# A graph convolution and masked attention in one kernel: VectorE's norms and the split of x dealt to other slots

## The chip, the cores and the metric

The kernel runs on one core of one Trainium2 chip. The metric is device time in microseconds (us). The kernel before takes 953.97 us, the median of three runs (951.26 to 954.11). All times inside a profile are of one profiled execution and count from its first instruction.

## The reference

Sixteen batches of 512 nodes with 256 features go through one graph layer and one attention layer with the same adjacency matrix `adj` (512 x 512). Each layer ends with a residual and a layer norm; the attention layer has a second norm inside.

```python
norm_adj = adj * deg_inv_sqrt[:, None] * deg_inv_sqrt[None, :]
x = layernorm(x + norm_adj @ (x @ W_gcn) + b_gcn)            # first norm
q, k, v = split(x @ W_qkv)                                   # 8 heads of 32
attn = softmax(where(adj == 0, -inf, q @ k.T * scale))
o = (attn @ v) @ W_proj + b_proj
o = o + layernorm(o) * gamma + beta                          # second norm
x = layernorm(x + o)                                         # third norm
```

## The kernel before

Every matrix product but the masks and attn @ v is taken in three products of rounded float parts: an operand is split in a rounded `hi` part and the remainder `lo`. So x has `x_hi` and `x_lo` (after a multiplication by the degree's root), and so have z (x aggregated over neighbours), y transposed (`yt`), q and k (`stage_hi`, `stage_lo`) and the attention's result (`ot`). ScalarE makes most `hi` parts out of PSUM, VectorE the `lo` parts and both parts of x.

The work is a software pipeline, written out by hand. `step(i)` of each engine runs 16 slots, and in slot s each engine does its share of several batches at once: the scores and row maxima of batch i, the weighting of batch i-1, the output projection with second and third norm of batch i-2 (`back`), the queries and keys of batch i+1 (`front`), and the graph layer of batch i+2 (`first`). A step with all of these is a middle step; i runs from -2 to 17. Each engine carries out its own list in order and waits at semaphores. In every slot TensorE makes two transposed score tiles (`score_t`: mask product L472, then L476 on top of it), two score tiles (`score`, L452) and then something else; VectorE masks the two score tiles and takes their row maxima (`mask_and_max`, L781), with other work before and behind; ScalarE exponentiates them (L597) and the transposed tiles (L589).

The scores have two banks: a score waits until VectorE has masked the tile two turns before. The softmax's denominators become 16 columns c per half of the heads (`c_column`, L757 to L762, in slots 1 and 9). TensorE transposes them, VectorE copies them out (`c_row_copy`, L771, slots 2 and 10), and two DMAs of 8 KB put them as rows into `q_stack` (`load_c`). The transposed scores of that half read them: for the first half at slot 12 of the same step. The second score of slot 10 uses the bank that L771 has to free.

SyncE issues all transfers, in order, on one queue: for the q and k of a batch and half of the heads, three loads of 256 KB each from `stage_hi` and `stage_lo` (`load_stack`, L284, released by VectorE's `stage_lo`, L743, in slots 7 and 8 for the first half, 13 and 0 for the second); the c rows (L269); x in halves of 256 KB into one buffer `x_raw` (`load_x`, L261, released when the half before is split and its bias is added); the results (`store`). Step 0 has its own order, because batch 0's second half of q and k comes late: `stage_lo` of slots 3 and 4.

`split_x(b, t)` (L701 x_hi, L703 x_lo) splits tile t of four; tiles 0, 1 need the first half of x and 2, 3 the second. GpSimd (POOL) makes three kinds of additions of 128x512: x plus the graph layer's bias (`add_bias`, L943, per half), y plus beta (`add_beta`, L970), and o onto that (`add_o`, L960). They are paced by VectorE and by x's loads, in GpSimd's own order.

The second norm is `ln2_stats`, `ln2_rstd`, `ln2_add` (L843, L848), the third `ln3_stats` and `ln3_finish` (L861). ScalarE computes their roots in slots 7 and 12, and SyncE's `load_x` of batch i+3 stands in step i.

## Time and profile before

| | before |
|---|---|
| timed runs | 953.97 us (951.26 to 954.11) |
| profiled execution | 953.49 us, span 951.7 us |
| TensorE busy (PE) | 871.3 us, 92% |
| VectorE (DVE) | 776.5 us, 82% |
| ScalarE (ACT) | 756.5 us, 79% |
| GpSimd (POOL) | 132.5 us, 14% |
| mean granted TensorE clock | 0.969 |

The shares are over the whole span, with the filling and draining of the pipeline. A busy TensorE is not TensorE at its peak, since its matmuls are pipelined and their ends are modelled; a start that comes late tells more than a busy share. In the profile PE is TensorE's matmuls, PEld its weight loads, SPq SyncE's queue, "<-" behind an idle time what ended it. An index of a batch is 0 to 15, and step i begins with the first masking of batch i.

### The profile page before, as it was taken

The page shows a single profiled execution, that of the slowest core. Times are in us where ns is not written, and L with a number is a line of the kernel's source. Part 1 is how long each engine was busy: PE and PEld are TensorE (multiplying, and loading weights), DVE is VectorE, ACT ScalarE, POOL GpSimd, SP SyncE. Part 2 cuts the span into 40 slices and gives each one's busy share as a digit, 9 for nine tenths or more (in the row PEclk, how much of TensorE's full clock was granted, in tenths as well). Part 3 has the DMA queues.
Part 4 walks back from the last instruction along what each step waited for, and adds up shares of the span by engine and source line. Part 5 has one row for each costly group of instructions (what it writes and reads, how often), then busy time and mean ns, then how long its engine had stood idle before and what let it go on. Part 6 is the DMA issues. An engine that isn't in the chain of part 4 may idle for free. (4 is left out here: it accounts for less than half of the span.)

```text
span 951.7 us, 15590 instructions
## 1 busy us (share of the span) xinstructions
PE 871.3 (92%) x4684; PEld 561.0 (59%) x4684; DVE 776.5 (82%) x2384; ACT 756.5 (79%) x1875; POOL 132.5 (14%) x114
## 2 busy tenths in 40 slices
PE   5777999999999999999999999999999999979782
PEld 4654656656575666656575666657565666636341
DVE  6666676888889898888989898888989888786945
ACT  4145798888889888888889898888888888889961
POOL 4101010111112021111102011111102011111111
PEclk9977899999999999999999999999999999999997
DMA  5359435273655636274655627265554626264001
GB/s 157 52 70 124 68 59 81 45 99 67 79 90 83 97 51 102 41 105 75 79 90 76 102 44 104 45 95 85 79 90 68 103 44 99 36 83 75 8 17 44
DMA packets 49188, 71.59 MB, mean 75 GB/s; under 512 B 5329, under 2 KB 23761, under 8 KB 49105
## 3 DMA queue, kind: packets, MB, share of 16 engines
q1 hardware_dynamic: 49104, 70.60, 48.3%
q8 instruction: 38, 0.62, 0.3%
q14 instruction: 46, 0.37, 0.2%
HBM read 11.27 MB, written 8.39 MB: 21 GB/s over the span
## 5 line engine op out<-in xcount | busy, mean ns | idle before, releaser
L597 ACT ACTIVATE neg_s<-neg_s,neg_max 128x512 f32<-128x512 f32 x512 | 369.7, 724 | 83.9 <-DVE neg_max L781 82.1
L781 DVE CUSTOM_DVE_ANT_0 neg_s<-ps,negmask 128x512 f32<-128x512 f32 x512 | 332.7, 685 | 60.0 <-issue 33.1
L589 ACT ACTIVATE pt<-ps 128x512 f32<-128x512 f32 x512 | 275.2, 593 | 19.7 <-PE ps L476 19.7
L476 PE MATMUL ps<-q_stack,k_stack 98*128 98x512 f32 x512 | 269.1, 583 | 9.1 <-DMA q_stack<-c_rows 9.0
L472 PE MATMUL ps<-negmask_t,ident_b 128*128 128x512 bf16 x512 | 200.1, 391 | 10.3 <-ACT pt L589 10.3
L452 PE MATMUL ps<-k_stack,q_stack 96*128 96x512 f32 x512 | 178.2, 419 | 22.8 <-DVE c_rows L771 10.8
L452 PEld LDWEIGHTS ps<-k_stack,q_stack 96*128 96x128 f32 x512 | 99.0, 194 | 63.4 <-DVE neg_max L781 18.5
L472 PEld LDWEIGHTS ps<-negmask_t,ident_b 128*128 128x128 bf16 x512 | 49.5, 97 | 126.9 <-issue 71.8
L489 PE MATMUL ps<-pt,v 128*32 128x512 f32 x1024 | 123.8, 601 | 0.0
L476 PEld LDWEIGHTS ps<-q_stack,k_stack 98*128 98x128 f32 x512 | 102.9, 201 | 13.1 <-issue 12.6
L597 ACT ACTIVATION_READ_ACCUMULATOR neg_s<-neg_s,neg_max 128x1 f32 x512 | 101.1, 197 | 0.0
L960 POOL TENSOR_TENSOR yb<-yb,o 128x512 f32<-128x512 f32 x32 | 41.1, 1285 | 309.2 <-DVE o L724 309.2
L943 POOL TENSOR_TENSOR xb<-x_raw,bias_g 128x512 f32<-128x512 f32 x31 | 40.0, 1290 | 274.8 <-DVE y L714 198.8
L970 POOL TENSOR_TENSOR yb<-y,beta 128x512 f32<-128x512 f32 x32 | 41.4, 1295 | 210.4 <-DVE o L848 210.4
L743 DVE SCALAR_TENSOR_TENSOR stage_lo<-ps,stage_hi 128x512 fp32r<-128x512 f32 x64 | 44.2, 690 | 24.6 <-ACT stage_hi L568 24.6
L489 PEld LDWEIGHTS ps<-pt,v 128*32 128x32 f32 x1024 | 26.7, 109 | 61.5 <-issue 58.5
L353 PE MATMUL ps<-at_hi,x_hi 128*128 128x512 f32 x128 | 52.7, 412 | 4.3 <-DVE at_lo L666 2.2
L321 PE MATMUL ps<-yt_hi,wq_hi 128*128 128x512 f32 x128 | 52.9, 413 | 1.7 <-DVE yt_lo L728 1.7
L321 PE MATMUL ps<-yt_lo,wq_hi 128*128 128x512 f32 x128 | 52.6, 411 | 0.0
L321 PE MATMUL ps<-yt_hi,wq_lo 128*128 128x512 f32 x128 | 52.6, 411 | 0.0
L353 PE MATMUL ps<-at_hi,x_lo 128*128 128x512 f32 x128 | 51.2, 400 | 0.0
L353 PE MATMUL ps<-at_lo,x_hi 128*128 128x512 f32 x128 | 51.0, 398 | 0.0
(96 smaller groups left out, 1418.6 us busy)
## 6 DMA issues: line engine op xcount, KB each, us to landing
q_stack<-stage_hi SPq DMA_DIRECT2D x64, 256.0 KB, 5.4
k_stack<-stage_hi SPq DMA_DIRECT2D x64, 256.0 KB, 7.7
q_stack<-stage_lo SPq DMA_DIRECT2D x32, 256.0 KB, 5.6
k_stack<-stage_lo SPq DMA_DIRECT2D x32, 256.0 KB, 9.9
out<-o SPq DMA_DIRECT2D x16, 512.0 KB, 6.0
x_raw<-in_x SPq DMA_DIRECT2D x31, 256.0 KB, 3.7
pt<-in_adj SPq DMA_DIRECT2D x2, 512.0 KB, 4.4
q_stack<-c_rows SPq DMA_DIRECT2D x64, 8.0 KB, 2.7
```

What stands on the lines that cost most here:

```text
L321: last = nc.tensor.matmul(dst, a, b, start=n == 0, stop=n == len(terms) - 1)
L353: last = nc.tensor.matmul(ps[:, misc_bank(c), :], p, q, start=half == 0 and n == 0, stop=half == 1 and n == len(terms) - 1)
L452: nc.tensor.matmul(ps[:, SA + turn % 2, :], q_stack[parity(b)][0:KS, g * J + j, t * P:(t + 1) * P], k_stack[parity(b)][0:KS, g * J + j, :] ...
L472: nc.tensor.matmul(ps[:, bank, :], ident_b[:, :], negmask_t[:, m, :], start=True, stop=False)
L476: nc.tensor.matmul(ps[:, bank, :], k_stack[parity(b)][0:KC, h, m * P:(m + 1) * P], q_stack[parity(b)][0:KC, h, :], start=False, stop=True) ...
L489: last = nc.tensor.matmul(ps[j * HD:(j + 1) * HD, AV, :], v[:, parity(b), m, h * HD:(h + 1) * HD], pt[:, u % PT_RING, j % 2, :], start=m = ...
L589: nc.scalar.activation(pt[:, (b * UNITS + u) % PT_RING, n, :], ps[:, st_bank(u, n)[0], :], ACT.Exp).then_inc(p_exp, 1)
L597: nc.scalar.activation(neg_s[:, (b * TILES + k) % MS_RING, :], neg_s[:, (b * TILES + k) % MS_RING, :], ACT.Exp, bias=neg_max[:, parity(b), ...
L743: nc.vector.scalar_tensor_tensor(stage_lo[:, which, :], ps[:, misc_bank(2 * g + which), :], (SCALE, 1.0)[which], stage_hi[:, which, :].bit ...
L781: nc.vector.tensor_tensor_reduce(out=neg_s[:, (b * TILES + k) % MS_RING, :], in0=ps[:, SA + (k if k < 4 else k + 1 if k < 20 else k + 2) % ...
L960: nc.gpsimd.tensor_tensor(yb[:, parity(b), tiles, :], yb[:, parity(b), tiles, :], o[:, tiles, :], ALU.add).then_inc(yo_set, 1)
L970: nc.gpsimd.tensor_tensor(yb[:, parity(b), tiles, :], y[:, parity(b), tiles, :], beta[:, :].unsqueeze(1).to_broadcast([P, 2, D]), ALU.add) ...
```

## The change

VectorE and GpSimd get the same operations in other slots, and SyncE issues one load at another place. TensorE's and ScalarE's lists stay word for word.

- `split_x` of tiles 0 and 1 moves from slots 1 and 3 of one step to slots 13 and 15 of the step before; tiles 2 and 3 move from slots 5 and 6 to slots 3 and 4. Its first wait is for the aggregation of the batch before (`z_sum`) instead of the product after it (`gcn_sum`).
- `ln2_add` moves from slots 8 and 9 to slots 7 and 10, `ln3_finish` from slot 13 to slot 12.
- GpSimd: `add_bias` of the first half is written in slot 15 of the step before, of the second half in slot 3 instead of 6, which puts it ahead of the two `add_o`; `add_beta` in slots 8 and 10 instead of 10 and 12.
- SyncE: `load_x` of the first half goes ahead of `load_c` of slot 10.
- The masks are made in slot 9 of step -1 instead of slot 12 of step -2.

```diff
@@ SyncE, step @@
                 load_stack(minus(i, -1), 0, 1)
+                load_x(minus(i, -3), 0)
                 load_c(i, 0)
-                load_x(minus(i, -3), 0)
@@ VectorE, split_x @@
                     if t == 0:
-                        wait(dve, gcn_sum, upto(2, b, 0))
+                        wait(dve, z_sum, upto(C, b, 0))
@@ VectorE, step @@
-                    if s in (8, 9):
-                        ln2_add(back, s - 8)
+                    if s in (7, 10):
+                        ln2_add(back, s // 10)
                     if s == 11:
                         ln3_stats(back)
-                    if s == 13:
+                    if s == 12:
                         ln3_finish(back)
-                    if s in (1, 3, 5, 6) and not (first_step(i) and s < 5):
-                        split_x(minus(i, -2), (1, 3, 5, 6).index(s))
+                    if s in (3, 4):
+                        split_x(minus(i, -2), s - 1)
+                    if s in (13, 15):
+                        split_x(minus(i, -3), s // 15)
...
-                    if s == 12 and first_step(i):
+                    if s == 9 and filling(i):
                         make_masks()
@@ GpSimd, step @@
-                    if s in (1, 6) and not first_step(i):
-                        add_bias(first, s // 6)
+                    if s == 3 and not first_step(i):
+                        add_bias(first, 1)
                     if s in (4, 5):
                         add_o(minus(i, 2), s - 4)
-                    if s in (10, 12):
-                        add_beta(i, s // 2 - 5)
+                    if s in (8, 10):
+                        add_beta(i, s // 2 - 4)
+                    if s == 15:
+                        add_bias(minus(i, -3), 0)
```

SyncE's queue in slots 7 to 10 of a middle step, before: the last k loads, the two c rows and x.

```order
L284 DMA k_stack<-stage_hi 32x4x512 [waits st_made,qk_lo_set]
L284 DMA k_stack<-stage_hi 32x4x512
L284 DMA k_stack<-stage_lo 32x4x512
L269 DMA q_stack<-c_rows 1x16x128 [waits c_rows_set]
L269 DMA q_stack<-c_rows 1x16x128
L261 DMA x_raw<-in_x 128x2x256 [waits xb_set,x_split]
```

The same place after the change.

```order
L284 DMA k_stack<-stage_hi 32x4x512 [waits st_made,qk_lo_set]
L284 DMA k_stack<-stage_hi 32x4x512
L284 DMA k_stack<-stage_lo 32x4x512
L261 DMA x_raw<-in_x 128x2x256 [waits xb_set,x_split]
L269 DMA q_stack<-c_rows 1x16x128 [waits c_rows_set]
L269 DMA q_stack<-c_rows 1x16x128
```

The load of x now stands between the k loads and the c rows, with no wait for the c rows ahead of it.

VectorE at the end of step -1, before: the remainders of z of batch 1, its first residual (y), its statistics, and then the first masking of batch 0.

```order
L728 TENSOR_TENSOR z_lo<-ps,z_hi 128x512 [waits z_hi_set] x2
L714 SCALAR_TENSOR_TENSOR y<-ps,d_inv,xb 128x256 [waits xb_set,gcn_sum]
L714 SCALAR_TENSOR_TENSOR y<-ps,d_inv,xb 128x256
L714 SCALAR_TENSOR_TENSOR y<-ps,d_inv,xb 128x256 [waits xb_set,gcn_sum]
L714 SCALAR_TENSOR_TENSOR y<-ps,d_inv,xb 128x256
L788 BN_STATS stats<-y 128x6 [waits r_set]
L788 BN_STATS stats<-y 128x6
L781 ISA neg_s,neg_max<-ps,negmask 128x512 [waits sa_made,consts_made]
```

The same place after the change.

```order
L728 TENSOR_TENSOR z_lo<-ps,z_hi 128x512 [waits z_hi_set] x2
L701 TENSOR_SCALAR x_hi<-x_raw,d_inv 128x256 [waits x_loaded,z_sum]
L703 SCALAR_TENSOR_TENSOR x_lo<-x_raw,d_inv,x_hi 128x256 [waits x_hi_set]
L714 SCALAR_TENSOR_TENSOR y<-ps,d_inv,xb 128x256 [waits xb_set,gcn_sum]
L714 SCALAR_TENSOR_TENSOR y<-ps,d_inv,xb 128x256
L714 SCALAR_TENSOR_TENSOR y<-ps,d_inv,xb 128x256 [waits xb_set,gcn_sum]
L714 SCALAR_TENSOR_TENSOR y<-ps,d_inv,xb 128x256
L788 BN_STATS stats<-y 128x6 [waits r_set]
L788 BN_STATS stats<-y 128x6
L701 TENSOR_SCALAR x_hi<-x_raw,d_inv 128x256
L703 SCALAR_TENSOR_TENSOR x_lo<-x_raw,d_inv,x_hi 128x256 [waits x_hi_set]
L781 ISA neg_s,neg_max<-ps,negmask 128x512 [waits sa_made,consts_made]
```

Two splits of batch 2 came in from step 0; the first of them, with its wait for x, stands ahead of y.

VectorE in slots 3 and 4 of step 0, before: the remainder of q for batch 0's second half, two maskings, a split whose x is there already, and the remainder of k.

```order
L743 SCALAR_TENSOR_TENSOR stage_lo<-ps,stage_hi 128x512 [waits qk_hi_set]
L781 ISA neg_s,neg_max<-ps,negmask 128x512 [waits row_exp,sa_made,consts_made]
L781 ISA neg_max 128x1
L781 ISA neg_s,neg_max<-ps,negmask 128x512 [waits row_exp,sa_made,consts_made]
L781 ISA neg_max 128x1
L701 TENSOR_SCALAR x_hi<-x_raw,d_inv 128x256
L703 SCALAR_TENSOR_TENSOR x_lo<-x_raw,d_inv,x_hi 128x256 [waits x_hi_set]
L743 SCALAR_TENSOR_TENSOR stage_lo<-ps,stage_hi 128x512 [waits qk_hi_set]
```

The same place after the change.

```order
L743 SCALAR_TENSOR_TENSOR stage_lo<-ps,stage_hi 128x512 [waits qk_hi_set]
L781 ISA neg_s,neg_max<-ps,negmask 128x512 [waits row_exp,sa_made,consts_made]
L781 ISA neg_max 128x1
L781 ISA neg_s,neg_max<-ps,negmask 128x512 [waits row_exp,sa_made,consts_made]
L781 ISA neg_max 128x1
L701 TENSOR_SCALAR x_hi<-x_raw,d_inv 128x256 [waits x_loaded]
L703 SCALAR_TENSOR_TENSOR x_lo<-x_raw,d_inv,x_hi 128x256 [waits x_hi_set]
L743 SCALAR_TENSOR_TENSOR stage_lo<-ps,stage_hi 128x512 [waits qk_hi_set]
```

The split of slot 3 is now that of the second half of x, so it has the wait for the load that stood in slot 5.

## Rows read from the trace of the kernel before

**Rows 1.** Windows by stage: stretch, its length, busy PE, PEld, DVE, ACT, POOL, clock, DMA.

```profile
110.70:810.00 699.30, 679.00 (x3748) 436.29 (x3747) 606.67 (x1887) 604.06 (x1506) 96.62 (x75) 1.00 0.53 79
```

**Rows 2.** Timeline (start, duration), DVE: first masking of batches 0, 1 and 14.

```profile
55.27 0.69 DVE L781 CUSTOM_DVE_ANT_0 neg_s<-ps,negmask 128x512 f32<-128x512 f32 x1 [3.28 <-PE ps L452]
...
110.67 0.69 DVE L781 CUSTOM_DVE_ANT_0 neg_s<-ps,negmask 128x512 f32<-128x512 f32 x1
...
810.04 0.69 DVE L781 CUSTOM_DVE_ANT_0 neg_s<-ps,negmask 128x512 f32<-128x512 f32 x1
```

**Rows 3.** Timeline, PE, slots 10 and 12 of step 8, a middle step.

```profile
521.37 0.50 PE L452 MATMUL ps<-k_stack,q_stack 96*128 96x512 f32 x1 [0.79 <-DVE c_rows L771]
...
525.89 0.39 PE L472 MATMUL ps<-negmask_t,ident_b 128*128 128x512 bf16 x1
526.33 0.47 PE L476 MATMUL ps<-q_stack,k_stack 98*128 98x512 f32 x1
```

**Rows 4.** Timeline, SyncE's queue, step 8: first stack load, c rows.

```profile
511.34 0.62 SPq L284 DMA_DIRECT2D q_stack<-stage_hi  x1
...
521.34 1.21 SPq L269 DMA_DIRECT2D q_stack<-c_rows  x2
```

**Rows 5.** By tile, q_stack: landing of c rows issued at 494.0, then 521.3.

```profile
DMA to landing us min/median/max: 1.8/1.8/1.8
...
DMA to landing us min/median/max: 4.2/4.3/4.3
```

**Rows 6.** Timeline, DVE, step 8, slots 3 to 7.

```profile
499.92 0.38 DVE L701 TENSOR_SCALAR x_hi<-x_raw,d_inv 128x256 fp32r<-128x256 f32 x1
...
505.81 0.35 DVE L701 TENSOR_SCALAR x_hi<-x_raw,d_inv 128x256 fp32r<-128x256 f32 x1
...
506.74 0.69 DVE L728 TENSOR_TENSOR ot_lo<-ps,ot_hi 128x512 fp32r<-128x512 f32 x1
...
509.84 0.35 DVE L701 TENSOR_SCALAR x_hi<-x_raw,d_inv 128x256 fp32r<-128x256 f32 x1
...
510.62 0.69 DVE L743 SCALAR_TENSOR_TENSOR stage_lo<-ps,stage_hi 128x512 fp32r<-128x512 f32 x1
```

**Rows 7.** Timeline, POOL, step 8: o's first addition, beta's first.

```profile
498.86 1.29 POOL L960 TENSOR_TENSOR yb<-yb,o 128x512 f32<-128x512 f32 x1 [16.04 <-DVE o L724]
...
516.99 1.29 POOL L970 TENSOR_TENSOR yb<-y,beta 128x512 f32<-128x512 f32 x1 [11.93 <-DVE o L848]
```

**Rows 8.** By tile, c_parts: L762's durations in ns (min/median/max).

```profile
L762 DVE TENSOR_TENSOR c_parts<-c_col,c_parts x32: 174/178/1141, 85.2 to 909.5; 128x16 fp32r<-128x16 f32 x32
```

**Rows 9.** Timeline, DVE, step 14, slot 6.

```profile
829.35 0.69 DVE L728 TENSOR_TENSOR ot_lo<-ps,ot_hi 128x512 fp32r<-128x512 f32 x1 [0.84 <-ACT ot_hi L580]
```

**Rows 10.** By tile: landing of k_stack issued 43.1, x_raw issued 43.8, x_raw issued 500.8.

```profile
DMA to landing us min/median/max: 11.1/11.1/11.1
...
DMA to landing us min/median/max: 11.0/11.0/11.0
...
DMA to landing us min/median/max: 2.9/2.9/2.9
```

**Rows 11.** Timeline, DVE, end of step -1 and step 0.

```profile
49.02 0.88 DVE L714 SCALAR_TENSOR_TENSOR y<-ps,d_inv,xb 128x256 f32<-128x256 f32 x2 [1.85 <-PE ps L321]
50.45 0.87 DVE L714 SCALAR_TENSOR_TENSOR y<-ps,d_inv,xb 128x256 f32<-128x256 f32 x2 [0.56 <-PE ps L321]
...
64.47 0.69 DVE L743 SCALAR_TENSOR_TENSOR stage_lo<-ps,stage_hi 128x512 fp32r<-128x512 f32 x1
...
67.13 0.69 DVE L743 SCALAR_TENSOR_TENSOR stage_lo<-ps,stage_hi 128x512 fp32r<-128x512 f32 x1
...
74.76 1.47 DVE L701 TENSOR_SCALAR x_hi<-x_raw,d_inv 128x256 fp32r<-128x256 f32 x1 [2.35 <-DMA x_raw<-in_x]
76.27 1.36 DVE L703 SCALAR_TENSOR_TENSOR x_lo<-x_raw,d_inv,x_hi 128x256 fp32r<-128x256 f32 x1
77.55 0.68 DVE L781 CUSTOM_DVE_ANT_0 neg_s<-ps,negmask 128x512 f32<-128x512 f32 x1
```

## The prediction

> **What bounds the kernel now.** I read the windows by stage first. Between the first masking of batch 1 (110.67) and that of batch 14 (810.04), thirteen steps take 699.4 us, 53.8 each, and TensorE is busy in 679 of the 699 [rows 1, 2]. So TensorE sets the pace, and the question is where it still waits. Its timeline in one middle step shows two places that repeat in every step [rows 3]. The second score of slot 10 starts after 0.79 us without work, released by the copy of the c rows on VectorE (L771). Later, in slot 12, the mask product L472 starts at 525.89 and its partner L476 only at 526.33; in an unhindered pair the partner follows almost at once. That L476 reads the c rows in q_stack, so it waits for a DMA.
>
> Next the queue. SyncE issues the six stack loads from 511.34 on and the c rows at 521.34 [rows 4]. The c rows are 8 KB. Issued at 494.0, with nothing in front, they land after 1.8 us; issued at 521.3, behind the stack loads, after 4.2 to 4.3, at 526.2 [rows 5]. So they stand in line behind the stacks, and the stacks' stream begins when VectorE gives the first stage_lo of slot 7, at 510.62 [rows 6]. That makes one closed circle: VectorE from slot 2 to slot 7, 15 us of copying, TensorE at slot 12, and TensorE's work up to the next slot 2. I see no place in it that is waiting for something else for long, so what is added between slot 3 and slot 12 on VectorE or in the queue is added to the step.
>
> **The change, part by part.** The sum is made against the profiled execution's own 953.49 (span 951.7 and 1.8 around it), which lies among the three timed runs (median 953.97).
>
> (1) The second norm's addition leaves slot 9, and slot 8's half goes to slot 7. The c rows are then copied as soon as TensorE has transposed them, and the 0.79 us at slot 10 goes. Also GpSimd's yb addition, at 516.99 now, no longer meets the tiny L762: that row reads 174/178/1141 ns, so a meeting costs 0.96 us [rows 7, 8]. Both gains lie before slot 12. TensorE would reach L476 earlier and wait there for the same landing: late next is the c row DMA. I cost the two at nothing in the middle steps.
>
> (2) Two of the four splits of x leave slots 5 and 6 and one comes to slot 4 (the one of slot 3 stays one). From x_hi at 505.81 to ot_lo at 506.74 a split takes 0.93, and from 509.84 to 510.62 it takes 0.78 [rows 6]. So 1.71 goes and about 0.87 comes, 0.84 less before the stacks start. But the split of slot 5 stood in a hole: ot_lo waits for ScalarE, which first has to exponentiate a row that VectorE has just masked. In step 14, where no x is left to split, ot_lo idles 0.84 us for exactly that [rows 9]. So the 0.84 is spent waiting: 0.
>
> (3) GpSimd's order becomes bias, o, o instead of o, o, bias. The second half of x is now asked for right behind the c rows of slot 2 (issued at 494.0, two issues) rather than after slot 3's split. I put that issue at 495.3, an estimate from the c rows' issue; alone in the queue x lands after 2.9 us [rows 10], so at 498.2. The bias addition then runs 498.2 to 499.5 and o's addition, which ran at 498.86 [rows 7], starts behind it and ends at 500.8. The split's x_hi starts at 499.92 and now ends at 500.30 [rows 6]. Held until the addition ends, as L762 is held for a whole addition, it ends at 500.9: +0.6 us, at the head of the circle. From below: beside the last 0.2 us of an addition x_hi took 0.38, hardly longer than the 0.35 of the one at 505.81, so the cost could be 0.03. From above: x_lo held too, another 1.3. I take 0.6, because L762 shows a hold to the end. The Trainium skill (SBUF — State Buffer, section "SBUF: two separate sides") says that VectorE's two-input or two-port operations and GpSimd exclude each other for a whole instruction, and do not share. By that rule the term is 0.6; by sharing, as the 0.38 alone would allow, it is 0.03, and the sum below would be 7 us less.
>
> (4) The first half of x is asked for ahead of the c rows of slot 10 instead of behind. It is ready to go once the k loads are issued, so it stands in line between the stacks and the c rows. What it takes there I read from the start: the last k load, issued at 43.1, landed after 11.1, and x, issued at 43.8 behind it, after 11.0 [rows 10], so 0.6 us after it. From above, x alone needs 2.9 with its latency, of which the 1.8 of an 8 KB copy is latency: 1.1, and twice that if it shares with other traffic. From below nothing, if the c rows pass it. I take 0.6.
>
> So a middle step grows by 0 + 0.6 + 0.6 = 1.2 us. It holds for steps 1 to 12 (step i loads x of batch i+3, and there are 16): 14.4 us. Step 13 has the collision alone: 0.6.
>
> (5) The start. The first split of batch 2 now stands ahead of r_add of batch 1, and its x lands at 54.8 (43.8 + 11.0). VectorE is in order, so the two pairs of y additions that now start at 49.02 and 50.45 and take 0.9 each [rows 11], and everything behind them, stand behind that DMA. The first masking comes after 54.8 and two splits (0.9 each), 1.8 of additions and two statistics: past 58.4 instead of 55.27 [rows 2]. TensorE's own work in the first slots covers some of the 3; I keep 2. Then, in step 0, the third split stands in slot 3, ahead of slot 4's stage_lo, while its x is issued only behind the three q loads that slot 3's stage_lo released. Now that stage_lo is at 64.47 and x is there at 74.76, after VectorE has waited 2.35 us, that is from 72.4 on [rows 11]. From 67.13 to 72.4 it did slot 4's and slot 5's work in the shadow of the load. That 5.3 us now stands behind the load, with round trips to TensorE and ScalarE that lose their cover (1 more), and the second stage_lo starts the k load 10 us later. Step 0 also has the 0.6 of (4), rounded to 1. Together 2 + 5.3 + 1 + 1, so 9. Bounds: 5 (only the moved work) to 12 (all of the first delay, and TensorE's clock staying low for longer).
>
> (6) The last steps. In steps 14 and 15 there is no x, and L762's hold of 0.96 goes where ScalarE waits for VectorE's masks: -2 in all, bounds 0 and -4. The third norm's end one slot earlier lets nothing go earlier on SyncE, because the store stands behind a q load that waits for slot 13's stage_lo.
>
> Sum: 953.5 + 9 + 14.4 + 0.6 - 2 = 975.5, forecast 975.
>
> **The rivals.** A: only the start is slower. If the c rows pass x in the queue and x_hi shares the port, a middle step gains or loses next to nothing: 953.5 + 9 - 2 = 960.5. The 4.3 us of c rows behind the stacks speaks against it. B: only the middle steps are slower; the early loads land sooner because the queue is free, and step 0's delay is covered by its other waits: 953.5 + 15 - 2 = 966.5. Against it: x cannot be issued before the q loads. C: both holds are full and x takes 1.1 or more: 13 steps at 2, 12 at the start, -2 at the end: 989.5. For it: x_lo, at 76.27 now, takes 1.36 when additions follow one another (that is why the masking behind it starts at 77.55 [rows 11]). D, the other side: faster. The wait at slot 10 (0.79) goes in 13 steps and the landing moves with it, because the stack loads start a split (0.87) earlier; that is 10 us, 944 with an unhurt start. It decides if the c rows' landing comes at least 0.8 earlier counted from the step's start and the start loses under 10. For it: every removed split is real work on a VectorE that hardly idles from slot 2 to slot 7. Against it: the 0.84 hole at ot_lo, and x in front of the c rows. E: gain and loss cancel, 953.5.
>
> **How the numbers follow.** Forecast 0.46, A 0.21, B 0.11, C 0.12, D 0.06, E 0.04. About 0.3% (3 us) is what a measurement of this kernel can tell from no change. So faster 0.06, same 0.04, slower 0.90. The forecast's own range, with 0.2 to 1.8 per middle step and 5 to 12 at the start, is 959 to 988; with A and most of C the range is 957 to 990.
>
> **What would show it.** In the profile after: the first masking near 59 instead of 55; an idle x_hi of about 8 us near 70, released by x's DMA, with slot 4's stage_lo behind it; in a middle step the x load issued ahead of the c rows, the c rows landing about 1.2 us later counted from the previous slot 2, and L476 of slot 12 waiting 1.5 us or more; no wait of a score for L771; x_hi of slot 3 near 1 us long beside GpSimd's o addition; L762 always 0.18; thirteen steps of some 55 us. A step of 53 us or a first masking at 55 would prove me wrong.

## The result and the profile after

The changed kernel takes 979.33 us (median of four runs, 978.35 to 981.65) where the kernel before takes 954.04 in the same series: a ratio of 1.0273, 95% interval 1.0252 to 1.0295. It is 25 us slower; 975 was forecast, in a range of 957 to 990. The profiled execution took 981.65 (span 979.8), the longest of the four.

Windows of the kernel after, one for the filling, step 0, the thirteen middle steps and the end; the columns are those of [rows 1].

```profile
0.00:60.43 60.43, 37.95 (x168) 30.95 (x169) 33.33 (x70) 15.52 (x29) 15.20 (x23) 0.88 0.45 97
60.43:121.17 60.74, 41.90 (x168) 31.07 (x170) 37.71 (x107) 35.71 (x89) 5.23 (x4) 0.78 0.54 74
121.17:835.65 714.48, 682.30 (x3680) 436.36 (x3744) 601.95 (x1883) 604.18 (x1505) 96.12 (x75) 1.00 0.51 77
835.65:979.80 144.15, 114.05 (x598) 59.74 (x606) 97.78 (x327) 101.98 (x256) 15.30 (x12) 0.91 0.26 44
```

Each boundary is the first masking of batch 0, 1 or 14, so the first column stands against [rows 1, 2]. The start has grown from 110.67 to 121.17 (10.5), the thirteen middle steps from 699.4 to 714.5 (15.1, 1.16 a step), the end from 141.7 to 144.15 (2.5). Together that is the difference of the two spans, 28.1; the other runs of the changed kernel have spans of 976.6 to 977.6, so 2 to 3 us of it belong to this execution alone.

**The start.** VectorE's timeline after, at the end of step -1 and in step 0; the bracket is the idle time before the instruction and what ended it.

```profile
56.64 0.35 DVE L701 TENSOR_SCALAR x_hi<-x_raw,d_inv 128x256 fp32r<-128x256 f32 x1 [7.14 <-DMA x_raw<-in_x]
57.03 0.48 DVE L703 SCALAR_TENSOR_TENSOR x_lo<-x_raw,d_inv,x_hi 128x256 fp32r<-128x256 f32 x1
57.43 1.65 DVE L714 SCALAR_TENSOR_TENSOR y<-ps,d_inv,xb 128x256 f32<-128x256 f32 x4
...
60.43 0.68 DVE L781 CUSTOM_DVE_ANT_0 neg_s<-ps,negmask 128x512 f32<-128x512 f32 x1
...
77.50 1.45 DVE L701 TENSOR_SCALAR x_hi<-x_raw,d_inv 128x256 fp32r<-128x256 f32 x1 [7.52 <-DMA x_raw<-in_x]
78.99 1.37 DVE L703 SCALAR_TENSOR_TENSOR x_lo<-x_raw,d_inv,x_hi 128x256 fp32r<-128x256 f32 x1
80.27 0.68 DVE L743 SCALAR_TENSOR_TENSOR stage_lo<-ps,stage_hi 128x512 fp32r<-128x512 f32 x1
```

Twice VectorE stands over 7 us before a split, for x's transfer, with work ready behind it: the y additions first (now one block of four at 57.43, before two pairs from 49.02 on [rows 11]), then slot 4's stage_lo (80.27 instead of 67.13).

**A middle step.** VectorE's timeline after, step 8, slots 2 to 7.

```profile
512.96 0.28 DVE L771 CAST c_rows<-ps 32x128 fp32r<-32x128 f32 x1 [1.73 <-PE ps L460]
...
519.14 1.07 DVE L701 TENSOR_SCALAR x_hi<-x_raw,d_inv 128x256 fp32r<-128x256 f32 x1
...
527.15 0.69 DVE L728 TENSOR_TENSOR ot_lo<-ps,ot_hi 128x512 fp32r<-128x512 f32 x1 [0.75 <-ACT ot_hi L580]
...
530.25 0.68 DVE L743 SCALAR_TENSOR_TENSOR stage_lo<-ps,stage_hi 128x512 fp32r<-128x512 f32 x1
```

GpSimd's timeline after, the same stretch.

```profile
517.52 1.29 POOL L945 TENSOR_TENSOR xb<-x_raw,bias_g 128x512 f32<-128x512 f32 x1 [15.62 <-DMA x_raw<-in_x]
518.77 1.28 POOL L962 TENSOR_TENSOR yb<-yb,o 128x512 f32<-128x512 f32 x1
```

The bias addition runs first and pushes the o addition to 518.77; x_hi of slot 3 is held beside it, 1.07 us where it took 0.38 [rows 6, 7], and ends 0.16 after it. ot_lo idles 0.75 for ScalarE, as it did in step 14 before [rows 9].

SyncE's queue after, the same step.

```profile
530.96 0.62 SPq L284 DMA_DIRECT2D q_stack<-stage_hi  x1
...
536.89 0.55 SPq L261 DMA_DIRECT2D x_raw<-in_x  x1
540.59 1.21 SPq L269 DMA_DIRECT2D q_stack<-c_rows  x2
```

The two c rows by tile, after: time from issue to landing.

```profile
DMA to landing us min/median/max: 5.3/5.4/5.5
```

The c rows land 5.3 to 5.5 us after their issue, instead of 4.2 to 4.3 [rows 4, 5], behind x. TensorE's timeline after, step 8, at slots 4, 9 and 12:

```profile
521.43 0.63 PE L381 MATMUL ps<-ident,y 128*128 128x128 f32 x4 [1.00 <-issue]
...
535.59 1.11 PE L452 MATMUL ps<-k_stack,q_stack 96*128 96x512 f32 x2 [0.55 <-DVE neg_max L781]
...
545.64 0.39 PE L472 MATMUL ps<-negmask_t,ident_b 128*128 128x512 bf16 x1
546.61 0.47 PE L476 MATMUL ps<-q_stack,k_stack 98*128 98x512 f32 x1 [0.58 <-DMA q_stack<-c_rows]
```

L476 follows L472 by 0.97; before it was 0.44 [rows 3]. TensorE also stands 1.00 at the transposes of y (L381), where it stood 0.31 before, and 0.55 at the first score of slot 9. The transposes need a bank that VectorE's o addition (L724) gives free, and that stands behind the held split: it ends at 521.33 and they start at 521.43 (501.41 and 501.52 in the kernel before). So the hold reaches TensorE there too. Over the whole execution the page's costliest groups show the exchange of waits. Two of them in the kernel before:

```profile
L476 PE MATMUL ps<-q_stack,k_stack 98*128 98x512 f32 x512 | 269.1, 583 | 9.1 <-DMA q_stack<-c_rows 9.0
...
L452 PE MATMUL ps<-k_stack,q_stack 96*128 96x512 f32 x512 | 178.2, 419 | 22.8 <-DVE c_rows L771 10.8
```

The same two groups after:

```profile
L476 PE MATMUL ps<-q_stack,k_stack 98*128 98x512 f32 x512 | 270.8, 583 | 15.5 <-DMA q_stack<-c_rows 14.4
L452 PE MATMUL ps<-k_stack,q_stack 96*128 96x512 f32 x512 | 177.6, 419 | 17.0 <-DVE neg_max L781 11.1
```

The scores no longer wait for L771; the c rows' DMA and VectorE's maskings have taken its place.

### The profile page after: what moved, and what is told of

Read it like the earlier page. It is cut to its first block, busy times and chain, and to the rows that moved or that the text cites. A ratio compares the mean times of both kernels' runs of the same rounds, so it can differ in the third digit from the quotient of the medians.

```text
span 979.8 us, 15514 instructions
## 1 busy us (share of the span) xinstructions
PE 876.2 (89%) x4608; PEld 558.1 (57%) x4684; DVE 770.8 (79%) x2384; ACT 757.4 (77%) x1875; POOL 131.8 (13%) x114
## 4 chain that ended last, share of the span: by engine, by line
PE 49%; DVE 20%; ACT 9%; DMA 8%; issue 5%; SPq 1%; DVEq 0%; ACTq 0%
PE ps L321 17%; PE ps L489 10%; DVE neg_s L781 8%; PE ps L476 8%; DMA q_stack<-c_rows 7%; PE ps L452 7%; PE ps L472 5%; ACT neg_s L597 5%; PE ps L353 2%; DVE o L724 2%; DVE stats L788 1%; ACT pt L589 1%; DVE o L843 1%; ACT yt_hi L558 1%; DVE x_hi L701 1%
## 5 line engine op out<-in xcount | busy, mean ns | idle before, releaser
L476 PE MATMUL ps<-q_stack,k_stack 98*128 98x512 f32 x512 | 270.8, 583 | 15.5 <-DMA q_stack<-c_rows 14.4
L452 PE MATMUL ps<-k_stack,q_stack 96*128 96x512 f32 x512 | 177.6, 419 | 17.0 <-DVE neg_max L781 11.1
L472 PE MATMUL ps<-negmask_t,ident_b 128*128 128x512 bf16 x436 | 170.6, 391 | 10.3 <-ACT pt L589 10.3
L452 PEld LDWEIGHTS ps<-k_stack,q_stack 96*128 96x128 f32 x512 | 98.3, 193 | 59.1 <-DVE neg_max L781 38.7
L489 PE MATMUL ps<-pt,v 128*32 128x512 f32 x1024 | 130.3, 629 | 0.0
L472 PEld LDWEIGHTS ps<-negmask_t,ident_b 128*128 128x128 bf16 x512 | 49.5, 97 | 132.7 <-issue 73.1
L476 PEld LDWEIGHTS ps<-q_stack,k_stack 98*128 98x128 f32 x512 | 102.9, 201 | 18.8 <-issue 18.2
L597 ACT ACTIVATION_READ_ACCUMULATOR neg_s<-neg_s,neg_max 128x1 f32 x512 | 98.5, 192 | 0.0
L771 DVE CAST c_rows<-ps 32x128 fp32r<-32x128 f32 x32 | 8.9, 279 | 65.7 <-PE ps L460 65.7
```

The lines of the kernel that those rows point to most:

```text
L452: nc.tensor.matmul(ps[:, SA + turn % 2, :], q_stack[parity(b)][0:KS, g * J + j, t * P:(t + 1) * P], k_stack[parity(b)][0:KS, g * J + j, :] ...
L472: nc.tensor.matmul(ps[:, bank, :], ident_b[:, :], negmask_t[:, m, :], start=True, stop=False)
L476: nc.tensor.matmul(ps[:, bank, :], k_stack[parity(b)][0:KC, h, m * P:(m + 1) * P], q_stack[parity(b)][0:KC, h, :], start=False, stop=True) ...
L489: last = nc.tensor.matmul(ps[j * HD:(j + 1) * HD, AV, :], v[:, parity(b), m, h * HD:(h + 1) * HD], pt[:, u % PT_RING, j % 2, :], start=m = ...
L597: nc.scalar.activation(neg_s[:, (b * TILES + k) % MS_RING, :], neg_s[:, (b * TILES + k) % MS_RING, :], ACT.Exp, bias=neg_max[:, parity(b), ...
```

## The circle, measured in every kernel

The prediction's circle can be cut at three events of each step: the c-row copy of slot 2, the first stage_lo of slot 7 (VectorE's part), from the first q load's issue to the landing of slot 12's c rows (the queue's part), and from there to the next c-row copy of slot 2 (TensorE's part). The numbers are medians of steps 5 to 12, worked out from start and landing times in each trace. From stage_lo's start to the q issue there are 0.71 in every kernel. The three parts and this 0.71 follow one another, so together they make the step by construction; what tells something is which part an edit changes, and whether another part takes the change back. The mean step is that of the thirteen middle steps of one profiled execution, the time the median of all runs.

| kernel | VectorE | queue | TensorE | sum | mean step | time, ratio to before in its series |
|---|---|---|---|---|---|---|
| before | 16.89 | 14.83 | 21.30 | 53.0 | 53.8 | 954.0 |
| after | 17.35 | 15.59 | 21.30 | 54.2 | 55.0 | 979.3, 1.0273 |
| start_as_before | 17.38 | 15.57 | 21.30 | 54.3 | 55.0 | 970.2, 1.0166 |
| x_behind_c | 17.37 | 14.89 | 21.44 | 53.7 | 54.7 | 974.6, 1.0229 |
| bias_last | 17.23 | 15.58 | 21.30 | 54.1 | 54.8 | 976.9, 1.0252 |
| three_undone | 17.23 | 14.86 | 21.47 | 53.6 | 54.1 | 958.9, 1.0063 |
| o_behind_split | 16.61 | 14.84 | 21.48 | 52.9 | 53.7 | 951.3, 0.9987 |
| split_3_and_5 | 16.10 | 15.06 | 21.38 | 52.5 | 53.5 | 946.4, 0.9924 |
| x_ahead_again | 16.11 | 15.60 | 21.30 | 53.0 | 53.9 | 953.4, 1.0009 |
| norms_only | 16.88 | 14.86 | 21.48 | 53.2 | 54.0 | 954.7, 1.0023 |
| cand1 | 16.62 | 15.06 | 21.30 | 53.0 | 53.8 | 953.4, 1.0004 |
| cand2 | 16.41 | 14.95 | 21.62 | 53.0 | 53.8 | 957.9, 1.0056 |
| splits_only_5 | 16.10 | 14.84 | 21.57 | 52.5 | 53.2 | 944.5, 0.9921 |
| splits_beta_later | 16.10 | 14.85 | 21.30 | 52.3 | 52.9 | 940.9, 0.9883 |

## The experiments

**The start alone undone (start_as_before).**

```diff
-                    if s in (3, 4):
+                    if i > 0 and s in (3, 4):
                         split_x(minus(i, -2), s - 1)
-                    if s in (13, 15):
+                    if i >= 0 and s in (13, 15):
                         split_x(minus(i, -3), s // 15)
+                    if i <= 0 and s in (1, 3, 5, 6) and not (first_step(i) and s < 5):
+                        split_x(minus(i, -2), (1, 3, 5, 6).index(s))
...
```

The bias additions and the making of the masks get their old slots in these steps too.

> The changed kernel with steps -2, -1 and 0 given the old slots for the split of x, the bias additions and the masks' making; from step 1 on everything as changed. Theory (the start is lost behind x's DMA on an in-order VectorE, and nothing later gives it back): the first masking of batch 1 comes back from 121.2 to about 110.7, the thirteen middle steps stay at 54.9 to 55.0, the time is 979.3 - 10.5 = 969. Rival (the lost start is covered by waits that steps 1 to 3 have anyway): first masking near 110.7 too, but the middle longer, the time 976 to 979.

Measured: 970.19 us (964.74 to 972.30), ratio 1.0166 (1.0127 to 1.0204). The first masking of batch 1 is back at 111.0 and the middle steps stay at 55.0. The time falls by 9.1, where the window of the start had grown by 10.5. The start is a cost of its own that nothing later gives back.

**x behind the c rows again (x_behind_c).**

```diff
-                load_x(minus(i, -3), 0)
                 load_c(i, 0)
+                load_x(minus(i, -3), 0)
```

> The changed kernel with the first half of x asked for behind the c rows again, nothing else. Theory (x stands between the stacks and the c rows): from the first q load's issue to the c rows' landing 14.85 us instead of 15.5, a middle step 0.67 shorter, 979.3 - 12 x 0.67 = 971. Rival 1 (the c rows' place is not what ends the step; the waits at slots 4, 8 and 9 do): same landing gain, the time 978 to 979.5. Rival 2 (x now lands too late for slot 13's split): slower than 979.

Measured: 974.56 (972.97 to 975.89), ratio 1.0229 (1.0210 to 1.0247). The queue's part goes back by the whole 0.70, but 0.14 comes back in TensorE's part, which is the same 21.4 to 21.5 wherever the norms are new and x stands behind. The sum is 0.54 lower, which makes 6.5 us in 12 steps, and the time fell by 4.8: between theory and rival 1. (In the profiled execution steps 1 and 4, of 55.7 and 55.9 us, ran at a granted clock of 0.97; in the changed kernel step 1 alone did.)

**The bias addition last again (bias_last).**

```diff
-                    if s == 3 and not first_step(i):
+                    if s == 6 and not first_step(i):
                         add_bias(first, 1)
```

In slot 6 the addition comes behind the o additions of slots 4 and 5.

> The changed kernel with GpSimd's second bias addition behind its two o additions again (slot 6), nothing else. Theory (the bias pushes the o addition onto the split of slot 3, whose x_hi is held): x_hi of slot 3 near 0.38 instead of 1.07, c-row copy of slot 2 to the first stage_lo 16.9 instead of 17.3, a middle step 0.4 to 0.6 shorter: 979.3 - 13 x 0.5 = 973, between 971.5 and 974. Rival (the hold is spent where VectorE or TensorE waits anyway): x_hi near 0.38 all the same, the time 978 to 980.

Measured: 976.91 (974.42 to 978.56), ratio 1.0252 (1.0231 to 1.0273), a gain of 2.4 instead of 6. VectorE's timeline in this kernel, slots 3 and 4 of a middle step:

```profile
516.16 0.38 DVE L701 TENSOR_SCALAR x_hi<-x_raw,d_inv 128x256 fp32r<-128x256 f32 x1
...
519.46 0.96 DVE L701 TENSOR_SCALAR x_hi<-x_raw,d_inv 128x256 fp32r<-128x256 f32 x1
```

GpSimd's timeline beside it:

```profile
517.74 1.28 POOL L962 TENSOR_TENSOR yb<-yb,o 128x512 f32<-128x512 f32 x1 [1.35 <-DVE o L724]
518.98 1.29 POOL L945 TENSOR_TENSOR xb<-x_raw,bias_g 128x512 f32<-128x512 f32 x1
```

Slot 3's x_hi is free, as both sides expected. But the bias addition, now behind the second o addition, meets the split of slot 4 and holds that one: 0.96 us. The hold was moved, not removed, and neither theory had seen it.

**The three together (three_undone).** The edits of the three runs above in one kernel; in step 1 and later:

```diff
-                load_x(minus(i, -3), 0)
                 load_c(i, 0)
+                load_x(minus(i, -3), 0)
...
-                    if s == 3 and not first_step(i):
-                        add_bias(first, 1)
...
+                    if s == 6 and i > 0:
+                        add_bias(first, 1)
```

> The three edits of the other runs together (old start, x behind the c rows, bias behind the o additions); what stays of the change is the norms' new slots and the splits of slots 13, 15, 3 and 4. Theory (three separate causes that add up): 979.3 - 10.5 - 8 - 6.5 = 954 to 956. Rival (the middle costs share one wait, so that undoing both gives no more than the larger): 979.3 - 10.5 - 8 = 961. Second rival (the norms' own slots cost time too, at scores 18 and 19): 957 to 962, with PE waiting about 0.6 in slot 9 of each step.

Measured: 958.91 (955.92 to 960.96), ratio 1.0063 (1.0038 to 1.0087). It is 20.4 us below the changed kernel, where the three single gains make 16.3. That is no proof that one cost hid another: the runs of start_as_before alone lie 7.6 us apart. In the circle the gains add up, 0.54 for x and 0.13 for the bias alone, 0.68 together, and so do the spans of the profiled executions, 9.7, 8.6 and 5.0 alone and 23.3 together. The middle is 54.1 a step, 0.3 above the kernel before: VectorE's 17.23 with the hold of slot 4, and TensorE's 21.47.

**The split of slot 4 in slot 5 (split_3_and_5).** The kernel of the last run, and:

```diff
-                    if i > 0 and s in (3, 4):
-                        split_x(minus(i, -2), s - 1)
+                    if i > 0 and s in (3, 5):
+                        split_x(minus(i, -2), 2 + s // 5)
```

> The kernel with the three edits undone, and besides the split of slot 4 moved on to slot 5, so that GpSimd's two o additions meet only the split of slot 3. Theory (in that kernel the hold has only moved: x_hi of slot 4 takes 0.95 beside the second o addition; and that 0.6 is spent ahead of the stacks): x_hi of slot 5 at 0.35, a middle step 54.27 - 0.5 = 53.8, time 958.9 - 6.5 = 952. Rival (the 0.5 left is the norms'): x_hi at 0.35 too, middle 54.2, time 958.

Measured: 946.35 (942.86 to 950.68), ratio 0.9924 (0.9898 to 0.9950): 12.6 us gone with one split one slot later, and some 7 below the kernel before. VectorE's timeline in this kernel, step 8:

```profile
504.09 0.35 DVE L701 TENSOR_SCALAR x_hi<-x_raw,d_inv 128x256 fp32r<-128x256 f32 x1
...
505.02 0.69 DVE L728 TENSOR_TENSOR ot_lo<-ps,ot_hi 128x512 fp32r<-128x512 f32 x1
...
508.12 0.69 DVE L743 SCALAR_TENSOR_TENSOR stage_lo<-ps,stage_hi 128x512 fp32r<-128x512 f32 x1
```

No hold, and the split fills the hole ahead of ot_lo. (The expectation named the second o addition as what held slot 4's x_hi; by the rows above it was the bias addition behind it.)

**The hold without the place (o_behind_split).** The three undone, splits in slots 3 and 4, and the second o addition, with the bias behind it, made to wait for the split:

```diff
                     pool.wait_ge(o_set, upto(2, b, h + 1))
+                    if h == 1 and live(minus(b, -4)):
+                        pool.wait_ge(x_split, upto(T, minus(b, -4), T))
```

> The kernel with the three edits undone (splits in slots 3 and 4, 54.27 a middle step, 958.9), and besides GpSimd's second o addition made to wait for the split of slot 4; place of the split as there. Moving that split to slot 5 took 12.6 us; this tells what of it was the hold by the o addition and what the hole in slot 5, where ot_lo waits for ScalarE. Theory 1 (the hold): x_hi of slot 4 at 0.35 instead of 0.95, ot_lo idles some 0.8 to 1.3, a middle step 54.27 - 0.6 = 53.7, time 951. Theory 2 (the hole: what goes ahead of it is spent waiting there): x_hi at 0.35 and ot_lo's idle time up by the same 0.6, a middle step 54.2, time 957 to 959.

Measured: 951.34 (949.40 to 954.67), ratio 0.9987 (0.9972 to 1.0001), theory 1. VectorE's timeline in this kernel, step 8:

```profile
502.35 0.34 DVE L701 TENSOR_SCALAR x_hi<-x_raw,d_inv 128x256 fp32r<-128x256 f32 x1
...
506.38 0.69 DVE L728 TENSOR_TENSOR ot_lo<-ps,ot_hi 128x512 fp32r<-128x512 f32 x1 [0.76 <-ACT ot_hi L580]
...
509.48 0.69 DVE L743 SCALAR_TENSOR_TENSOR stage_lo<-ps,stage_hi 128x512 fp32r<-128x512 f32 x1
```

GpSimd's timeline beside it:

```profile
503.36 1.29 POOL L966 TENSOR_TENSOR yb<-yb,o 128x512 f32<-128x512 f32 x1 [4.07 <-DVE x_lo L703]
```

The hold alone is 0.62 of VectorE's part (17.23 to 16.61) and 7.6 us of time; the idle 0.76 at ot_lo stays as it was. The place, slot 4 instead of 5, is the other 0.51 and 5.0 us.

**x ahead of the c rows, where nothing else is late (x_ahead_again).** The kernel with splits in slots 3 and 5, with `load_x` ahead of `load_c` again.

```diff
+                load_x(minus(i, -3), 0)
                 load_c(i, 0)
-                load_x(minus(i, -3), 0)
```

> The fastest kernel so far (old start, splits in slots 13, 15, 3 and 5, norms as changed, 53.1 a middle step, 946.4), with the first half of x asked for ahead of the c rows again. In the changed kernel undoing this gave 4.7 us of the 8 that its 0.67 in the queue would make in 12 steps, where TensorE also lost time at slot 4. Theory (the rest was covered by those other losses, and here there are none): the whole 0.6 to 0.67 per step, 946.4 + 8 = 954. Rival (0.4 is all that it costs): 946.4 + 5 = 951.

Measured: 953.36 (950.86 to 959.09), ratio 1.0009 (0.9991 to 1.0028) against 0.9924: 7.0 us, by the ratios 8.1, near the theory's 8. The intervals, some 2 us to either side, do not clearly rule out the rival's 5. In the two profiled executions the step grows by 0.4 (53.5 to 53.9) and not by 0.67; that of the kernel without x ahead was the slowest of its four (950.68). So x costs 0.4 to 0.6 a step here; which, is open.

**The norms alone, on the kernel before (norms_only).**

```diff
-                    if s in (8, 9):
-                        ln2_add(back, s - 8)
+                    if s in (7, 10):
+                        ln2_add(back, s // 10)
...
-                    if s == 13:
+                    if s == 12:
                         ln3_finish(back)
...
-                    if s in (10, 12):
-                        add_beta(i, s // 2 - 5)
+                    if s in (8, 10):
+                        add_beta(i, s // 2 - 4)
```

> The kernel before with the norms' part alone: second norm's additions in slots 7 and 10, third norm's end in slot 12, GpSimd's beta additions in slots 8 and 10; splits, bias and loads of x as before. Theory of the prediction (the wait at slot 10 and the hold of L762 go, and the c rows' landing at slot 12 takes their place): middle steps 53.8, time 953. Rival 1 (slot 7's additions, ahead of masks 16 and 17, make scores 18 and 19 wait and the second stage_lo late; this is the 0.5 per step left when the other three edits are undone, 54.27 against 53.8): 953.3 + 13 x 0.5 = 960. Rival 2 (the gains count): 953.3 - 13 x 0.8 = 943.

Measured: 954.71 (951.86 to 957.72), ratio 1.0023 (1.0007 to 1.0038). The page's L452 in this kernel:

```profile
L452 PE MATMUL ps<-k_stack,q_stack 96*128 96x512 f32 x512 | 179.3, 420 | 21.5 <-DVE neg_max L781 13.1
```

In the kernel before it is 22.8 in all, 10.8 of it for L771. The wait has changed its releaser, and little else: the c rows are issued earlier and land at the same time after the first q load (14.86). The rival's 0.5 a step is not there; 0.2 is, in TensorE's part.

**Two other placements (cand1, cand2).** On the kernel before: the split of slot 3 in slot 1, ahead of the c-row copy, and half of the second norm's addition from slot 9 to 10; then the same with ScalarE's root of the third norm a slot later and its end in slot 14 (the last two hunks).

```diff
-                    if s in (1, 3, 5, 6) and not (first_step(i) and s < 5):
-                        split_x(minus(i, -2), (1, 3, 5, 6).index(s))
+                    if s in (5, 6) or s == 1 and not first_step(i):
+                        if s == 1:
+                            split_x(minus(i, -2), 0)
+                        split_x(minus(i, -2), (1, 5, 6).index(s) + 1)
...
-                    if s in (8, 9):
-                        ln2_add(back, s - 8)
+                    if s in (8, 10):
+                        ln2_add(back, s // 10)
...
-                    if s == 13:
+                    if s == 14:
                         ln3_finish(back)
...
-                    if s == 12:
+                    if s == 13:
                         inverse_root(back, 2)
```

> The kernel before with the split of slot 3 moved to slot 1, behind the other one there and ahead of the c-row copy, where VectorE idles 1.40 for the transposed c rows (0.87 of work fits), and the second half of the second norm's addition moved from slot 9 to slot 10 behind the c-row copy and z_lo. Theory (the circle from the c-row copy of slot 2 through VectorE to the stacks and to slot 12 sets the step): first stage_lo 16.1 instead of 16.9 after the c-row copy, no wait of a score for L771, a middle step 53.8 - 0.8 = 53.0, time 953.3 - 13 x 0.8 = 943. Rival (TensorE is bound by its own 52.2 of work per step and the copy of slot 2 comes later by part of the split): 949 to 953.

> The kernel of the run before it, with ScalarE's root of the third norm in slot 13 instead of 12 and that norm's end in slot 14. In the kernel before, ScalarE idles 0.54 in slot 12 for the third norm's variance, with the exponential behind it that TensorE's L472 then waits for. Theory (that wait is on the path): 0.3 to 0.5 per step less than the run before it, 937 to 939. Rival (L472's wait is covered by the c rows' landing in the same slot, or slot 14's end of the norm delays r_add and slot 15's stage_lo): same as the run before it or up to 5 us more.

Measured: 953.36 (952.30 to 957.14), ratio 1.0004 (0.9990 to 1.0017), and 957.86 (955.17 to 960.39), ratio 1.0056 (1.0038 to 1.0075). VectorE's part is 16.62 in the first, not 16.1: with the split gone from slot 3, VectorE waits at slot 4 for y's transposed part. Its timeline there:

```profile
498.56 0.69 DVE L728 TENSOR_TENSOR yt_lo<-ps,yt_hi 128x512 fp32r<-128x512 f32 x1 [0.48 <-ACT yt_hi L558]
```

Most of its middle steps take 53.4, 0.25 below the kernel before, but two take 56, and there the windows show the clock, the column before the last two. A step of the one kind and one of the other, first kernel:

```profile
482.60:536.10 53.50, 52.02 (x287) 33.93 (x291) 47.52 (x149) 46.14 (x118) 7.67 (x6) 1.00 0.54 80
536.10:592.30 56.20, 53.55 (x287) 34.78 (x291) 47.59 (x149) 46.55 (x118) 7.66 (x6) 0.97 0.51 76
```

Why the clock fell in these two is not settled. The later root gains nothing in the circle (53.0 in both, 53.8 a step). Where the second kernel is longer in its profiled execution is the end: 147.6 us at a granted clock of 0.89, against 142.0 at 0.92.

**A version that beats both (splits_only_5, splits_beta_later).** The splits of slots 13, 15, 3 and 5, x behind the c rows, the bias last, the old start, and the norms in their old slots (the diff of the norms alone, taken back); then the same with GpSimd's first beta addition waiting for the c columns:

```diff
...
                     wait(pool, ln2_step, upto(LN2_STEPS, minus(b, 2), 16 + 4 * h))
+                    if h == 0:
+                        pool.wait_ge(c_step, upto(3 * G, b, 3))
```

> The same fastest kernel (x behind the c rows), with the norms and GpSimd's beta additions in their old slots, so that of the change only the splits of slots 13 and 15 (and 3 and 5) stay. Theory (the norms' slots are worth nothing or cost 0.2 a step, 54.04 against 53.8 when they alone are changed): a middle step 52.9 to 53.5, time 943 to 947. Rival (with the stacks 0.8 earlier the score's wait for L771 at slot 10 is what ends the step, so the norms' slots are needed to collect the gain): 949 to 953.

> The kernel of the run before it, and besides GpSimd's first beta addition made to wait for the c columns of slot 9, so that it never meets L762. Theory (L762's hold of 0.96 stands ahead of the c rows of slot 10, and with the stacks earlier it is on the path): L762 always near 0.18, no wait of a score for L771, 0.2 to 0.5 per step less than the run before it, 938 to 943. Rival (the addition now meets the second half of the second norm's addition in slot 9 and holds that instead): the same as the run before it, or 2 to 8 us more.

Measured: 944.53 (942.13 to 948.17), ratio 0.9921 (0.9895 to 0.9948): the norms' new slots are not needed for the gain. With the wait, 940.92 (939.74 to 943.98), ratio 0.9883 (0.9854 to 0.9912). VectorE's timeline in this kernel, slot 9:

```profile
509.25 0.17 DVE L762 TENSOR_TENSOR c_parts<-c_col,c_parts 128x16 fp32r<-128x16 f32 x1
...
510.62 0.94 DVE L843 SCALAR_TENSOR_TENSOR o<-o,mean_var,gamma 128x256 f32<-128x256 f32 x2
```

GpSimd's timeline beside it:

```profile
509.59 1.29 POOL L976 TENSOR_TENSOR yb<-y,beta 128x512 f32<-128x512 f32 x1 [12.99 <-DVE c_parts L762]
```

The addition now lies beside two maskings, which it does not hold, and L762 takes 0.17. TensorE's part falls from 21.57 to 21.30, 0.3 a step, as the theory had it. The 3.6 us between the two kernels fit that; with six and four runs, whose ranges overlap, the times alone would not show it.

## Why the prediction was right, and where not

**The bound.** The prediction's circle, from slot 2 over stage_lo, the queue and slot 12 back to slot 2, holds, though not because the parts sum up to the step, which they must. TensorE's part stays at 21.30 to 21.62 in all fourteen kernels. What an edit adds to VectorE's part or to the queue's, or takes from them, goes into the step nearly whole: from 16.10 and 14.85 (52.9 a step) to 17.35 and 15.59 (55.0).

**(1) The norms, costed at nothing.** Shown, within 0.2 a step: norms_only is 1.4 us above the kernel before. That the c rows' landing does not move when they are issued earlier was the reason given, and the table shows it. Where TensorE waits instead was not foreseen: in norms_only it waits 13.1 us at scores for maskings (5.6 before), behind slot 7's addition, and 8.7 at L476 for the c rows (9.0 before). L762 is never held after, as predicted.

**(2) The splits of slots 5 and 6, costed at nothing.** Nearly: with splits in 3 and 4 and no hold, VectorE's part is 16.61 against 16.89, a gain of 0.28. The hole at ot_lo took 0.56 of the 0.84.

**(3) The hold, +0.6.** Measured 0.74 (17.35 against 16.61). The steps came as worked out: the bias addition starts 4.56 after the c-row copy (worked out, from the copy at 493.74 in the kernel before: 4.5), x_hi ends 7.25 after it (7.2). The Trainium skill (SBUF — State Buffer, section "SBUF: two separate sides") says that GpSimd and a VectorE operation that runs in a two-port mode, or has two inputs in SBUF while GpSimd reads SBUF, take a shared pair of ports in turn, each for its whole instruction. The trace agrees: x_hi ends 0.15 to 0.16 after the addition in two kernels. The prediction's lower bound, by the 0.38 of [rows 6, 7], was a misreading: that x_hi too ends 0.15 after its addition (500.30 and 500.15), and it took hardly longer than 0.35 only because 0.23 of the addition was left.

**(4) x ahead of the c rows, +0.6.** Measured 0.76 in the queue's part, and 7.0 us in the run that adds it alone.

So a middle step was to grow by 1.2 and grew by 1.16 in the mean. The single terms were off by 0.28 (2), 0.14 (3) and 0.16 (4), the first in the other direction than the two others. That the sum came out so close is in part luck.

**(5) The start, 9.** Measured 10.5, but the two halves missed in opposite directions. The first masking comes 5.2 later, where 2 was kept of 3.1. Of this, 1.7 comes from ahead of the place that the prediction looked at: x was issued at 45.99, not 43.8, behind q and k loads that were late themselves, and landed at 56.55, not 54.8. VectorE's timeline in step -1, before:

```profile
34.36 1.29 DVE L728 TENSOR_TENSOR yt_lo<-ps,yt_hi 128x512 fp32r<-128x512 f32 x2 [0.60 <-ACT yt_hi L558]
...
39.11 0.68 DVE L743 SCALAR_TENSOR_TENSOR stage_lo<-ps,stage_hi 128x512 fp32r<-128x512 f32 x1
```

The same after:

```profile
32.04 2.33 DVE L823 TENSOR_SCALAR y<-y,mean_var,rstd 128x256 f32<-128x256 f32 x4
...
35.85 1.28 DVE L728 TENSOR_TENSOR yt_lo<-ps,yt_hi 128x512 fp32r<-128x512 f32 x2
...
40.84 0.69 DVE L743 SCALAR_TENSOR_TENSOR stage_lo<-ps,stage_hi 128x512 fp32r<-128x512 f32 x1 [3.71 <-ACT stage_hi L568]
```

Two splits (slots 3 and 4) now stand ahead of yt_lo, and the normalization of y (L823) took 2.33, where it took 1.38, with GpSimd's bias addition beside it (32.61 to 33.90). So the first stage_lo, which releases the q loads, comes 1.7 later. No run has this part alone. Step 0 then grew by 5.3, where 5.3 and 1 for round trips and 1 for x's place were worked out. Whether these two did not come or waits of TensorE covered them, the windows do not tell.

**(6) The end, -2.** This step missed: +2.5. The instructions of the end are the same in the kernels that follow. The window of the end of x_behind_c:

```profile
830.90:971.18 140.28, 110.70 (x608) 59.96 (x606) 97.85 (x327) 101.85 (x256) 15.32 (x12) 0.93 0.27 45
```

The same window of norms_only:

```profile
811.70:951.90 140.20, 110.58 (x598) 59.97 (x606) 97.72 (x327) 101.71 (x255) 15.31 (x12) 0.93 0.26 45
```

The same window of three_undone:

```profile
814.70:956.50 141.80, 110.30 (x608) 60.61 (x606) 98.03 (x327) 102.18 (x256) 15.32 (x12) 0.93 0.26 45
```

At a granted clock of 0.93, the 0.93 of the kernel before, the end takes 140.2 to 141.8, against that kernel's 141.7. At 0.91 it takes 144.2 after and 144.1 in start_as_before, but 142.6 in bias_last. So a gain of 1.4 may be there at equal clock, but it is no larger than the differences between executions, and the term of 2 was too large. What makes the clock fall once more is not settled.

The profiled execution took 6.1 us more than the sum's 975.5: 4.5 of it in the end, 1.5 in the start, 0.1 in the middle steps.

**What would show it.** L476 was to wait 1.5 us or more and follows L472 by 0.97: TensorE arrives late itself, after the waits at slots 4 and 9 shown above. The loss is spread over three places, of which the prediction named one.

**The rivals.** A fell with the queue's 15.6 and the held x_hi, B with the start, E with the time. C's full holds did not come: x_lo took its usual 0.48, and x added 0.76 and not 1.1. D was closer than its chance said: its mechanism, a step shorter by the split taken from ahead of the stacks, is real, and split_3_and_5 and splits_only_5 collect it (VectorE's part 16.10). In the changed kernel the hold, slot 4 and x's place in the queue took it away again.

## What to carry to other kernels

Cut the loop that closes on itself into its legs, by events in the trace, and put every moved instruction on a leg. Then undo edits together, not only singly, and compare the legs as well as the times: here the legs added up (0.54 and 0.13 against 0.68), while the medians (16.3 against 20.4 us) looked as if one cost hid another. Work taken out ahead of a late transfer pays only if it doesn't land beside an instruction of GpSimd that holds it, or in a slot before a wait that it would have filled. When moving an addition on GpSimd, list what VectorE does in the 1.3 us beside it, at the new place too.

## What the hardware showed that was not expected

An x_hi that starts with more than 0.2 us of an addition on GpSimd left ends 0.15 to 0.16 us behind that addition, wherever it starts: it took 1.07 with 0.91 of the addition left (after), 0.96 with 0.81 left (bias_last), and 0.38 with 0.23 left [rows 6, 7]. Alone it takes 0.35, and with 0.05 left it took 0.34 (bias_last, at 58.26). So the price is the rest of the addition less 0.2 us, and nothing where less is left. The L843 above fits: it starts 0.26 before the addition ends and is at most 0.07 longer than usual (by tile, the longest of 64 took 547 ns, the median 480).

The c rows land 14.83 to 14.89 us after the first q load's issue in most kernels where x stands behind them, whether they were issued 10.0 us after it (before) or 9.6 (x_behind_c): the six loads ahead set it. The Trainium skill (DMA: Bandwidth & Descriptors, section "Two DMAs through the same engine are not ordered") says that within one queue of one DMA engine descriptors start in order. The trace agrees: a transfer of x in front adds 0.5 to 0.8 us.
